# A transformer block on one core: linears and transposes in two row tiles of TensorE, all in four bank pairs

## The edit

All of TensorE's work but `pv` is issued in two row tiles. A transpose of 128 by 128 becomes two of 64 rows each, into the two banks of a pair; the engines that read it put the halves together. The linears' jobs come in twos that fill one bank pair: job part 0 computes product 0's upper rows with product 1's lower rows, and part 1 the other way round, so that each product's sum is made up of both tiles. `PSUM` is one ring of four pairs, and each TensorE job names its pair. TensorE's program is unrolled over all turns; the other engines keep their loops. Some evictions are merged (`v_out`, `op_out`, `f2_out`, `x*_hi`, `x*_lo`), the multiply of `normal_o` is split in two. The orders of all engines are new: of the 78 TensorE jobs of a turn before, the scores stood in 15 unbroken stretches.

```diff
 ORDER = {
     "PE": [
-        ("scores_max", 2, 1), ("scores_max", 3, 1), ("scores", 13, 0), ("o_t", 1, 0), ("f2", 1, -1),
-        ("f1", 4, -1), ("f1", 5, -1), ("scores_max", 4, 1), ("scores", 14, 0), ("scores_max", 5, 1),
...
+        ("scores", 15, -1, 0), ("scores", 16, -1, 3), ("f2", 0, -2, 2), ("scores", 17, -1, 0),
+        ("scores_max", 6, 0, 1), ("scores_max", 7, 0, 3), ("f2", 1, -2, 2), ("scores_max", 8, 0, 3),
+        ("scores", 18, -1, 0), ("f1", 4, -2, 1), ("scores_max", 9, 0, 2), ("scores", 19, -1, 0),
...
+CROSSED = ("op", "f1", "f2", "qk", "v")
...
-        p_att = [ps(f"p_att{j}", [P, 2, L]) for j in range(ATT)]
-        p_lin = [ps(f"p_lin{j}", [P, L]) for j in range(LIN)]
+        p_pair = [ps(f"p_pair{j}", [P, 2, L]) for j in range(RING)]
...
-            def transposed(dst, src, n):
-                for kb in range(KB):
-                    last = nc.tensor.transpose(dst[:, kb * P:(kb + 1) * P],
-                                               src[:, kb, n * P:(n + 1) * P], ident[:, :])
+            def transposed(dst, block, blocks):
+                for m in range(blocks):
+                    for j in range(2):
+                        r = slice(ROW * j, ROW * (j + 1))
+                        last = nc.tensor.transpose(dst[:, j, m * ROW:(m + 1) * ROW], block(r, m), ident[r, r])
                 return last
 
-            def product(dst, tiles, stationary, moving):
-                for m, (a, c) in enumerate(PARTS):
-                    for k in range(tiles):
-                        last = nc.tensor.matmul(dst, stationary(a, k), moving(c, k),
-                                                start=m == 0 and k == 0,
-                                                stop=m == len(PARTS) - 1 and k == tiles - 1)
+            def crossed(dst, part, products, ready=None):
+                for at in range(len(products[0])):
+                    addends = len(products[0][at][1])
+                    for m in range(addends):
+                        if ready:
+                            ready(m)
+                        for j in range(2):
+                            r, u = slice(ROW * j, ROW * (j + 1)), (j + part) % 2
+                            cols, sums = products[u][at]
+                            stationary, moving = sums[m]
+                            last = nc.tensor.matmul(dst[:, u, cols], stationary(r), moving(r),
+                                                    start=part == 0 and at == 0 and m == 0,
+                                                    stop=part == 1 and m == addends - 1, skip_group_check=True)
                 return last
 
             def job(what, n, b, i):
-                before = unit_before(what, n, i)
-                if before:
-                    wait(pe, free[before[0]], before[2], COUNT[before[0]], before[1] + 1)
-                dst = bank(what, n)
+                dst = banks(what, n)
+                if opens(what, n):
+                    before = unit_before(what, n, i)
+                    if before:
+                        wait(pe, free[before[0]], before[2], READ[before[0]], reads(*before[:2]))
+                else:
+                    wait(pe, first_part[what], b, PRODUCTS[what], n // 2 + 1)
...
-            steps(pe, ORDER["PE"], job)
+            steps(pe, ORDER["PE"], job, unrolled=True)
...
-                    nc.scalar.activation(dst[0][:, n, :], bank(kind, n)[:, :], ACT.Copy).then_inc(hi_done[kind], 1)
+                    nc.scalar.activation(halves(dst[0][:, :, :]), transposed(kind), ACT.Copy)\
+                        .then_inc(hi_done[kind], 1)
...
-                    wait(dve, mm["f2"], b, 4, n + 1)
-                    wait(dve, stored[n // 2], b, 16, 0)
-                    nc.vector.tensor_tensor(yf[:, n, :], bank("f2", n)[:, 0:D], b2_s[:, :], ALU.add)\
+                    wait(dve, mm["f2"], b, 2, n + 1)
+                    wait(dve, stored[n], b, 16, 0)
+                    nc.vector.tensor_tensor(yf[:, half, :], banks("f2", 2 * n)[:, :, 0:D],
+                                            b2_s[:, :].unsqueeze(1).broadcast_to([P, HB, D]), ALU.add)\
                         .then_inc(ev["f2"], 1)
```

More of the change, by code:

```diff
@@ new lines @@
+        ("f1", 7, -2, 3), ("scores_max", 11, 0, 0), ("pv", 3, -1, 2), ("max_t", 1, 0, 0), ("scores", 1, 0, 1),
+        ("o_t", 3, -1, 0), ("v", 0, 0, 2), ("o2", 0, -1, 0), ("scores_max", 12, 0, 1), ("v", 1, 0, 2),
+        ("x1", 0, 1, 1), ("scores", 2, 0, 3), ("op", 0, -1, 0), ("scores_max", 13, 0, 2), ("scores", 3, 0, 3),
+        ("op", 1, -1, 0), ("qk", 0, 1, 1), ("scores_max", 14, 0, 3), ("qk", 1, 1, 1), ("f2", 2, -2, 2),
+        ("scores", 4, 0, 0), ("scores_max", 15, 0, 1), ("f2", 3, -2, 2), ("scores", 5, 0, 3),
@@ new lines @@
+        ("max_t", 2, 0, 0), ("qk", 2, 1, 1), ("scores_max", 16, 0, 2), ("scores", 6, 0, 0), ("qk", 3, 1, 1),
+        ("scores_max", 17, 0, 3), ("pv", 0, 0, 0), ("scores", 7, 0, 3), ("scores_max", 18, 0, 2),
+        ("scores", 8, 0, 1), ("o_t", 0, 0, 3), ("scores", 9, 0, 2), ("scores_max", 19, 0, 0),
+        ("scores", 10, 0, 1), ("scores", 11, 0, 3), ("x2", 0, -1, 2), ("scores_max", 0, 1, 0), ("pv", 1, 0, 1),
+        ("scores", 12, 0, 0), ("scores_max", 1, 1, 3), ("f1", 0, -1, 2), ("scores_max", 2, 1, 0),
@@ L38 @@
[L38 to L42, removed]
@@ L80 @@
+        ("load_stack", 5, 9), ("load_row", 0, 9), ("load_stack", 6, 9), ("load_stack", 7, 9),
+        ("store_row", 1, 9), ("load_xa", 0, 11), ("load_row", 1, 9), ("load_stack", 0, 10), ("store_row", 2, 9),
+        ("store", 0, 7), ("load_row", 2, 9), ("load_stack", 1, 10), ("store", 1, 7), ("load_stack", 2, 10),
+        ("load_stack", 3, 10), ("load_xr", 0, 9),
+    ],
+}
+CROSSED = ("op", "f1", "f2", "qk", "v")
 LIN_UNITS = ("max_t", "o_t", "o2", "op", "x2", "f1", "f2", "x1", "qk", "v")
-STEPS = [job for job in ORDER["PE"] if job[0] in ("scores_max", "scores")]
@@ L83 @@
-UNITS = [job for job in ORDER["PE"] if job not in STEPS]
+PRODUCTS = {"max_t": 4, "o_t": 4, "o2": 1, "op": 1, "x2": 1, "f1": 4, "f2": 2, "x1": 1, "qk": 2, "v": 1}
+READ = {"scores_max": 20, "scores": 20, "max_t": 4, "pv": 4, "o_t": 4, "o2": 1, "op": 1, "x2": 1, "f1": 8, "f2": 2,
+        "x1": 1, "qk": 4, "v": 1}
+PAIR_OF = {job[:2]: job[3] for job in ORDER["PE"]}
 EVERY = [job for jobs in ORDER.values() for job in jobs]
@@ L139, in sandwich @@
         stack = sb("stack", [P, 2, PAIRS, L], F32R)
-        neg_max = sb("neg_max", [P, 2, 2, 2, KB])
+        max_bias = sb("max_bias", [P, 2, 4 * KB + D])
+        neg_max = [max_bias[:, j, 0:4 * KB].rearrange("p (s j k) -> p s j k", s=2, j=2) for j in range(2)]
+        bv_s, bo_s = [max_bias[:, j, 4 * KB:4 * KB + D] for j in range(2)]
         max_t = sb("max_t", [4 * KB, P], F32R)
@@ L180, in sandwich @@
         ev = {n: sem(f"ev_{n}") for n in LIN_UNITS}
+        first_part = {n: sem(f"first_{n}") for n in CROSSED}
         h_lo, den_done = sem("h_lo"), sem("den_done")
@@ L212, in sandwich, with banks, opens, reads @@
         free = {"scores_max": red_done, "scores": exp_done, "pv": ot_done, **ev}
-        def bank(what, which):
-            units, banks = (STEPS, p_att) if what in ("scores_max", "scores") else (UNITS, p_lin)
-            return banks[[job[:2] for job in units].index((what, which)) % len(banks)]
+        def banks(what, which):
+            return p_pair[PAIR_OF[what, which]]
+        def opens(what, which):
+            return what not in CROSSED or which % 2 == 0
         def unit_before(what, which, i):
[L220 to L225, removed]
+            jobs = [job for job in ORDER["PE"] if opens(*job[:2])]
+            mine = [job[:2] for job in jobs].index((what, which))
+            for at in range(mine - 1, -4 * len(jobs), -1):
+                name, n, off, pair = jobs[at % len(jobs)]
+                b = i + at // len(jobs) + off
+                if pair == PAIR_OF[what, which] and there(b):
                     return name, n, b
             return None
-        def steps(eng, jobs, job, early=None):
+        def reads(name, n):
+            return (n // 2 + 1) * READ[name] // PRODUCTS[name] if name in CROSSED else n + 1
+        def steps(eng, jobs, job, early=None, unrolled=False):
             def turn(i):
-                todo = [(what, n, i + off) for what, n, off in jobs if there(i + off)]
+                todo = [(what, n, i + off) for what, n, off, *_ in jobs if there(i + off)]
                 for at, (what, n, b) in enumerate(todo):
@@ L237, in turn @@
                     job(what, n, b, i)
+            if unrolled:
+                for i in range(-AHEAD, NB + BEHIND):
+                    turn(i)
+                return
             for i in range(-AHEAD, LOOP_FROM):
@@ L248, in two, with transposed, halves @@
             return ap.rearrange("p (a n) -> p a n", n=P)[:, 0:kb + 1:kb, :]
+        def transposed(kind):
+            return banks(kind, 0)[:, :, :].rearrange("p j (m t) -> p j m t", t=ROW)
+        def halves(ap):
```

(151 more changed lines are left out.)

147 lines of the change are left out of this document (43 added, 104 removed), and 3 rows, old and new, of the table ORDER.

## What the kernel has to compute

```python
def _attn(x):                                   # 32 x 512 x 256
    qkv = x @ w_qkv.T + b_qkv
    q, k, v = split into 16 heads of 16
    scores = einsum('bhqd,bhkd->bhqk', q * scale, k) + mask
    out = einsum('bhqk,bhkd->bhqd', softmax(scores), v)
    return out @ w_out.T + b_out

def _ffn(x):                                    # 256 -> 1024 -> 256
    return relu(x @ W1 + b1) @ W2 + b2

x = x + _layernorm(_attn(_layernorm(x)))
x = x + _layernorm(_ffn(_layernorm(x)))
```

## Baseline

| | |
|---|---|
| median time | 2209.72 us |
| profiled execution's own time | 2212.98 us |
| its span | 2211.2 us |
| mean granted TensorE clock | 0.979 of full speed |
| TensorE matmuls | 18048 |
| VectorE's largest group: the reduces for the maxima | 640, mean 1217 ns, 767.7 us |
| ScalarE's largest group: the exponentials | 640, mean 1042 ns, 643.8 us |
| chain that ended last, by line: linears L352, L455 | 29%, 16% |
| the same: scores L337, L334 | 9%, 5% |
| the same: values product L388, L384 | 6%, 5% |
| the same: transposes L345, L413, L396 | 4%, 3%, 1% |

### Its profile

How to read it: one execution, slowest core, us unless ns; L and a number is a source line. 1 busy time by engine, 2 the same in 40 slices (tenths; PEclk the granted TensorE clock), 3 DMA queues, 4 the chain that set the end, 5 groups by cost and what they waited for, 6 DMA issues and landing times.

```text
span 2211.2 us, 51167 instructions
## 1 busy us (share of the span) xinstructions
PE 2078.7 (94%) x18048; PEld 1620.5 (73%) x18048; DVE 1558.6 (70%) x3140; ACT 1413.9 (64%) x2437; POOL 771.2 (35%) x1161
## 2 busy tenths in 40 slices
PE   3899999999999999999999999999999999999985
PEld 2577777777777777777777778777777777777765
DVE  6577776677776677776777776677777677777632
ACT  1466666676666676666676766676666667676663
POOL 2033333333333333333343433333333334343334
PEclk8799999999999999999999999999999999999987
DMA  4333333333333333333333433333333333342300
GB/s 123 75 69 82 79 71 67 77 68 79 82 65 65 75 68 79 81 66 67 77 63 81 86 71 74 71 73 71 84 76 73 68 79 66 81 88 59 65 20 15
DMA packets 132740, 158.98 MB, mean 72 GB/s; under 512 B 29409, under 2 KB 82401, under 8 KB 132577
## 3 DMA queue, kind: packets, MB, share of 16 engines
q1 hardware_dynamic: 132048, 156.29, 33.3%
q10 hardware_dynamic: 528, 0.52, 0.1%
HBM read 38.21 MB, written 17.83 MB: 25 GB/s over the span
## 4 chain that ended last, share of the span: by engine, by line
PE 78%; DVE 9%; ACT 8%; issue 4%; POOL 1%; DMA 1%; ACTq 0%; DVEq 0%; POOLq 0%; SPq 0%
PE p_lin L352 29%; PE p_lin L455 16%; PE p_att L337 9%; PE p_lin L388 6%; PE p_att L334 5%; PE p_lin L384 5%; PE p_lin L345 4%; PE p_lin L413 3%; DVE qk L579 3%; DVE neg_max L564 2%; ACT probs L482 2%; ACT qk L501 2%; ACT h_hi L513 1%; DVE nmr_lny L641 1%; PE p_lin L396 1%
## 5 line engine op out<-in xcount | busy, mean ns | idle before, releaser
L564 DVE TENSOR_REDUCE neg_max<-p_att 128x4 f32<-128x1024 f32 (+1 forms) x640 | 767.7, 1217 | 239.0 <-PE p_att L337 139.2
L482 ACT ACTIVATE probs<-p_att 128x1024 f32<-128x1024 f32 x640 | 643.8, 1042 | 175.6 <-PE p_att L337 149.1
L693 POOL TENSOR_TENSOR h_lo<-h_f,h_hi 128x256 fp32r<-128x256 f32 x512 | 366.6, 737 | 672.4 <-ACT h_hi L513 668.4
L513 ACT ACTIVATE h_f<-p_lin,b_s 128x256 f32<-128x256 f32 x512 | 251.1, 490 | 208.0 <-PE p_lin L352 207.3
L352 PE MATMUL p_lin<-x_hi,w_hi 128*128 128x256 f32 (+1 forms) x1280 | 307.1, 321 | 23.1 <-ACT h_hi L513 9.3
L337 PE MATMUL p_att<-stack 49*128 49x256 f32 (+1 forms) x3072 | 300.0, 307 | 29.6 <-ACT probs L482 19.5
L337 PEld LDWEIGHTS p_att<-stack 49*128 49x128 f32 (+1 forms) x3072 | 218.2, 187 | 126.1 <-issue 66.7
L455 PE MATMUL p_lin<-w_hi,h_hi 128*128 128x256 f32 x1024 | 297.9, 291 | 3.0 <-ACT h_hi L513 1.9
L455 PE MATMUL p_lin<-w_lo,h_hi 128*128 128x256 f32 x1024 | 286.1, 279 | 0.0
L455 PE MATMUL p_lin<-w_hi,h_lo 128*128 128x256 f32 x1024 | 286.0, 279 | 0.0
L352 PE MATMUL p_lin<-x_lo,w_hi 128*128 128x256 f32 (+1 forms) x1280 | 285.6, 305 | 0.0
(11 more groups left out here) (77 smaller groups left out, 2978.5 us busy)
## 6 DMA issues: line engine op xcount, KB each, us to landing
stack<-qk SPq DMA_DIRECT2D x1536, 64.0 KB, 2.3
xr<-x SPq DMA_DIRECT2D x32, 512.0 KB, 4.0
out<-yf SPq DMA_DIRECT2D x64, 256.0 KB, 2.5
xa<-x SPq DMA_DIRECT2D x31, 512.0 KB, 4.4
shift_rows<-max_t SPq DMA_DIRECT2D x128, 8.0 KB, 1.4
stack<-shift_rows SPq DMA_DIRECT2D x128, 8.0 KB
probs<-w SPq DMA_DIRECT2D x2, 512.0 KB, 4.9
probs<-w_qkv_t SPq DMA_DIRECT2D x2, 384.0 KB, 5.1
```

The costliest lines, as they stand in the source:

```text
L482: nc.scalar.activation(probs[:, prob_slot(quad, c), :, :], bank("scores", n)[:, :, :], ACT.Exp, scale=SCALE).then_inc(exp_done, 1)
L513: last = nc.scalar.activation(dst, bank("f1", n)[:, u * HALF:(u + 1) * HALF], ACT.Relu, bias=b1_s[:, m:m + 1])
L564: nc.vector.tensor_reduce(dst, src, axis=AX.X, op=ALU.max, negate=True).then_inc(red_done, 1)
L693: last = nc.gpsimd.tensor_tensor(h_parts[1][:, m, :], h_f[:, n % 2, u, :], h_parts[0][:, m, :].bitcast(F32), ALU.subtract)
```

## Forecast, written ahead of the run

TensorE, busy for 94% of the span, was taken to bound the kernel. Gains of 3.6, 1.7 and 1.8 us per batch, 227 us in all, less 80 us of new waits, gave about 150 us: 2060 us, range 1970 to 2170 us.

## On the chip

Faster: a run takes 4.8% less time than it did.

The changed kernel takes 2106.2 us (2102.0 to 2106.9, four runs) against 2209.2 us before: a ratio of 0.9524, 95% interval 0.9512 to 0.9537, 103 us or 4.8% less. Its profiled execution took 2102.0 us, with a span of 2100.2 us, 111 us less than the span before.

The account below looks back on a forecast made before the run.

Parts of the forecast that it names:

- Changes of form: Between scores and full-height matmuls: 0.33 us lost per stretch of scores, 11 of 15 stretches go, 3.6 us per batch gained.
- The linears' rate: In the linears: 288 units of 256 columns become pairs at 0.112 instead of 0.118 us, 1.7 us per batch gained.
- The transposes' rate: In TensorE's transposes: 0.06 instead of 0.10 us for each of 44, 1.8 us per batch gained.
- New waits: TensorE waiting more often for one of four shared bank pairs: 2.5 us per batch, 80 us in all, lost.
- Beginning and end: Fill and drain around the 32 batches: no term of their own; 7.1 us per batch made 227 us in all.
- The way to the other side: In the linears: pairs at 0.13 us cost 3.5 us more per batch, with 5 us new waits near 2270 us; slower: chance 0.11.

## Review

### Why the prediction was right, and which steps missed

The forecast was 2060 us, in a range of 1970 to 2170 us; 2106.2 us were measured, a gain of 103 us instead of 150 us. The main cause it named holds: the kernel became faster because TensorE hardly changes between full-height and row-tiled matmuls any more, 8 times per batch instead of 31, at 0.2 us each. With the linears alone put back to full height, in the same order, it takes 2294.7 us instead of 2106.2; with the transposes alone 2185.7; with both 2299.3, which is slower than the kernel before.

- **Changes of form.** A change of form is a place where TensorE goes from full-height matmuls, row tiles or column tiles to another of the three. The prediction read 0.33 us for each stretch of scores from the starts in the timeline, and took 11 of 15 stretches away: 3.6 us per batch. One change costs 0.2 us, 0.41 us for going in and out: the last two matmuls of a linear, four score pairs and the next two linear matmuls take 1.35 us with full-height linears and 0.94 us in row tiles. The 0.33 us left out what the last full-height matmuls before a stretch lose, about 0.1 us. The order before had 31 changes per batch, counting those to and from the values product, the one after has 8. That is 4.6 us. Against it stands a cost that was not foreseen: ten times per batch the row-tiled transposes are left, and the next matmuls take up to 0.1 us more (0.10 us behind eight pairs, 0.07 us behind four), at most 1.0 us in all. Net 3.6 us or a little more, near the number forecast by luck, since two errors cancel.
- **The linears' rate: this step failed.** The prediction took 0.112 us for a pair of two half-height matmuls where a full-height one takes 0.118 us, and booked 1.7 us per batch. In most linears a pair takes 0.118 us as before. Part of the second feed-forward product runs at 0.113 us, but full-height matmuls did so too in the kernel before. By the starts inside the jobs the linears gained 0.2 us per batch, and with the linears put back to full height in the new order the same rates stand in the trace, so even that is not the row tiles'. The missing 1.5 us are 48 us over 32 batches, the largest miss and as much as the whole gap of 46 us between forecast and result; the other misses partly cancel. The 2.0 us per batch by which the linears' time fell come almost wholly from changes of form at their beginnings and ends.
- **The transposes' rate.** Forecast 1.8 us per batch, with 0.06 us for each of 44. A pair takes 0.067 us, a full-height one took 0.1025 us: 1.4 us for 40 of them; the other four, of the maxima, are single ones. With the changes that they would cause, the transposes in row tiles are worth 80 us.
- **New waits.** Forecast 2.5 us per batch, for waits for a pair. The three terms above come to 5.2 us and 3.9 us were measured, so 1.3 us are left, or somewhat more if the cost behind the transposes is below 1.0 us. Only a part of that is shown. With each reduce for the row maxima reading half of its keys the changed kernel gained 25 us and the kernel before 19 us, so waits that end with a reduce grew by about 0.2 us per batch. About 0.3 us per batch is the clock, below. Waits for a pair, as the prediction thought, are in the trace: scores now wait for the readers of the transposed maxima, of `f1` and of `o_t`, whose pairs they take over, 27.8 us in 100 waits, which the scores of the kernel before never did. But other waits went, and TensorE's idle time in all grew only from 1.8 to 2.1 us per batch. The remainder is what the sum leaves and was not seen as a wait; which part the ring makes and which the order was not taken apart.
- **Beginning and end.** The prediction multiplied by 32 batches and left the rest alone. The first values product starts 4.7 us later (79.8 instead of 75.1 us); what follows the last batch's first one takes as long as before (110.3 and 110.8 us).
- **The way to the other side.** The prediction gave a chance of 0.11 to a slower kernel, if the pairs of 64 rows did not overlap fully and took 0.13 us each. They overlap fully: two linear pairs take 0.23 us, as two full-height matmuls do. The 2270 us named for that case do not follow from its own terms: 3.5 and 5 us of cost against 3.6 and 1.8 us of gain leave 3.1 us per batch, about 2310 us.
- **The rest of the change** brings nothing by itself. New order, one ring, merged evictions and no loop, with linears and transposes at full height, take 2299.3 us, 88 us more than before, with 49 changes of form per batch instead of 31. With the transposes at full height, putting TensorE's loop back changed 2185.7 us to 2187.0 us.

The Trainium skill, "TensorEngine Tiling (Array Packing)", section Key Properties, says that changing the tiling mode, not only the tile, drains TensorE, and that different tiles can load weights and multiply in parallel. This case's traces agree with both: 0.2 us for each change, and 0.12 us for a pair of tiles in the same form, which is what one full-height matmul takes. The drain itself is not seen in them.

### What to carry to other kernels

Where small row-tiled matmuls alternate with full-height ones, count the changes of form per unit of work and read their cost from the starts on both sides of a boundary (0.2 us here), not from the durations. Splitting a full-height matmul in two half-height ones on two banks cost nothing here, and gained nothing in rate, so the whole stream can be brought into one form, and then the order may mix jobs as finely as the waits want. An order made for one form does not carry over: in the other it was 4% slower than the old one.

### What the runs showed of the hardware

TensorE's clock fell in the midst of busy work. In the changed kernel the granted clock went to half eight times between 200 and 1900 us, in the kernel before once, with the linears alone at full height 23 times, with both at full height never. In the changed kernel it fell each time behind a wait of 0.6 us for an exponential, in six of the eight with one of 0.2 us for `o_n` behind it, in a stretch of few and short matmuls. The same waits stand in nearly every batch, and in most the clock stayed. The windows of the changed kernel (busy times in us and matmuls by engine, then granted clock, DMA share, GB/s) and its timeline from the first of these waits:

```profile
945.30:948.80 3.50, 2.75 (x36) 1.82 (x34) 3.35 (x8) 3.50 (x5) 0.00 (x0) 1.00 0.60 142
948.80:952.30 3.50, 3.50 (x32) 1.48 (x32) 2.52 (x3) 2.64 (x3) 0.00 (x0) 0.51 0.44 77
```

```profile
946.75 0.46 PE L375 MATMUL p_pair<-ident,o_t 64*128 64x64 f32 x8 [0.58 <-ACT probs L528]
947.02 0.73 PE L364 MATMUL p_pair<-stack 49*128 49x256 f32 x8
947.67 0.50 PE L361 MATMUL p_pair<-stack 49*128 49x512 f32 x2
948.34 0.51 PE L361 MATMUL p_pair<-stack 49*128 49x512 f32 x2 [0.17 <-DVE o_n L650]
948.69 0.91 PE L375 MATMUL p_pair<-ident,xr 64*128 64x64 f32 x16
949.48 0.80 PE L361 MATMUL p_pair<-stack 48*128 48x512 f32 x2
950.20 1.93 PE L426 MATMUL p_pair<-probs,values 128*32 128x512 f32 x8
951.91 1.67 PE L430 MATMUL p_pair<-probs,values 128*32 128x256 f32 x24
953.51 0.51 PE L364 MATMUL p_pair<-stack 49*128 49x256 f32 x4
```

The level in the second window is the lower of the two, 1.2 GHz. Two batches later the same waits stand ahead of the same jobs, and the clock stays at 2.4 GHz (the window with the waits, then the jobs), so the waits alone do not decide it:

```profile
1070.20:1073.60 3.40, 2.65 (x34) 1.72 (x32) 3.25 (x8) 3.40 (x5) 0.00 (x0) 1.00 0.65 143
```

```profile
1073.58 0.66 PE L375 MATMUL p_pair<-ident,xr 64*128 64x64 f32 x16
...
1077.09 0.51 PE L364 MATMUL p_pair<-stack 49*128 49x256 f32 x4
```

From the 16 transposes to the end of the values product it takes 4.82 us at the lower clock (948.69 to 953.51) and 3.51 us at the higher (1073.58 to 1077.09): 1.3 us for each fall, some 10 us of this kernel's 2106, and some 30 us of the one with full-height linears alone. That is part of why the latter gains next to nothing over the kernel with both at full height (2294.7 and 2299.3 us), although its transposes are faster. What makes the clock fall was not tried. The second thing not expected is the 0.1 us behind row-tiled transposes. Whether full-height ones have it too cannot be read from the trace before: those that a linear follows stand behind scores, and the 0.20 us that this linear's first matmul takes there may be the change of form. What makes it was not tried.
